# A sixth rounded up, 19 weight pieces in place of 17, down products by block, and new engine orders in a one-layer perceiver kernel

## The chip, the cores and the metric

The kernel runs on the 8 cores of one Trainium2 chip, one batch element per core, with no traffic between cores. The metric is the device time of the slowest core in microseconds. Of the version before there are three runs: 104.38, 104.43 and 103.33 us, median 104.38.

## The reference, cut to what matters

```python
x = x + autocorr_attention(layernorm(x), ctx[:64])      # projections, FFT correlation, top 4 shifts, Wo
x = x + norm_attention(layernorm(x))                    # q/|q| * sum(k/|k| * v), W_out
x = x + fp4_ffn(layernorm(x))

def fp4_quant_dequant(x):                               # along blocks of 16 of the last dimension
    scale = maximum(max(abs(xb)) / 6.0, 1e-12)
    q = GRID[searchsorted(MID, abs(xb / scale))] * sign(xb) * scale
    # GRID 0 .5 1 1.5 2 3 4 6, MID .25 .75 1.25 1.75 2.5 3.5 5

def fp4_ffn(x):                                         # x 64 x 512, w_gate and w_up 1408 x 512, w_down 512 x 1408
    h = silu(Q(x) @ Q(w_gate).T) * (Q(x) @ Q(w_up).T)   # Q is fp4_quant_dequant
    return Q(h) @ Q(w_down).T
```

All three FFN weights are quantized on the chip, in float32, on every call. That is 2.16 million weights per core and most of the vector work.

## The kernel before

The 64 tokens of a core are folded so that 128 partitions hold two halves of the 512 columns. The attention parts are a chain of small products and small vector operations. The FFN weights come as **pieces** into a ring of 8 slots (`raw`, slot = piece mod 8). A full piece is 128 x 1024 float32 (512 KB): pieces 0 to 10 hold a 128-row tile of w_gate and the same tile of w_up, pieces 11 to 15 two of the eleven 128-column blocks of w_down, and piece 16 (128 x 512) the last block, split so that its transposed form lies on 64 partitions. "Half piece" below means one of 128 x 512.

Each piece u goes through these steps, which the order tables name by a letter and the piece's number:
- R (DVE): largest magnitude of each block of 16, into PSUM. C (DVE): times 1/6 and at least 1e-12, into `scl` in SBUF. V (DVE): reciprocal of `scl` into PSUM. Z (DVE): that times -(1 - 2^-24) into `rcp` in SBUF.
- N (POOL): piece times `rcp`, in place.
- A (ACT): square of the piece into `va` in PSUM. S and T (DVE): add and subtract a large number that depends on the square, which rounds to the fp4 grid. For four pieces (`POOL_ROUND`: 0, 3, 7, 12) POOL does S and T, on a table `vb` that ACT makes in two operations (A and B).
- W (POOL): times `scl`.
- t (PE): transposes of four 128 x 128 tiles into a PSUM bank, two t per full piece (t0 ... t33). t (ACT): the copy of the bank to `wgu` or `wd`.

Every engine is in order. `PE_ORDER`, `ACT_ORDER`, `DVE_ORDER`, `POOL_ORDER` and `LOADS` are written-out lists, and an engine waits at its next entry until the semaphores of that entry are there. The rings add waits: C(u) needs W(u-4), V(u) needs N(u-3), a load into a slot needs the transposes of the piece 8 before. All loads are issued by SP, in the order of `LOADS`.

Other names: kk and vv are the key and value products of the second attention (weights Wkk, Wvv), with kf the sum of squares after them; kn0 to kn4 (DVE) the reciprocal root of that sum, ending in `rkind`; qT the query product (Wqq); kvT the small product with `rkind`; aT (DVE) the operand for z, the product with W_out; r c v n s d m (DVE) with a (ACT) quantize the tokens (index 0) and the four chunks of h (index 1 to 4); xq the transpose of the quantized tokens; g, u, hT, dn the products and transposes of the FFN by `CHUNKS` of the hidden dimension (512, 512, 256, 128 columns); out the last addition. `fill10` are ten products of zeros on PE.

## Time and profile before

| | before |
|---|---|
| median of three runs | 104.38 us |
| lowest, highest | 103.33, 104.43 us |
| the profiled execution's own time | 103.62 us |
| its span on the slowest core (core 0) | 101.4 us |
| spans of the eight cores | 101.4, 99.1, 99.3, 100.1, 100.1, 100.1, 99.5, 100.5 us |
| busy on core 0 | DVE 82.5, POOL 80.4, PE 78.6, ACT 54.6 us |

The page is of core 0. The span runs from the first to the last instruction, 2.2 us less than the execution's own time. Rows of a timeline merge neighbours of one kind ("x2"), and an operation's end overlaps the next one's start by about 0.1 us, so start-to-start distances are a little shorter than durations.

### The profile page before, as it was taken

How to read it: one execution, taken by the hardware profiler on the slowest of the kernel's cores; microseconds unless marked ns; L12 is line 12 of the kernel's file. 1: busy time of each engine (PE TensorE's matmuls, PEld its weight loads, DVE VectorE, ACT ScalarE, POOL GpSimd, SP SyncE). 2: the span in 40 equal slices, each digit the busy share in tenths (PEclk: the TensorE clock that was granted, in tenths of full speed). 3: DMA queues.
4: the chain of work that ended last, by engine and by line, in shares of the span. 5: the costliest groups of instructions: out<-in, count | busy, mean ns of one | idle time of the engine just before them, and what ended most of it. 6: DMA issues, size and time to landing. Idle time of an engine off the chain costs nothing.

```text
span 101.4 us, 1757 instructions; the slowest of 8 cores (99.1 to 101.4 us)
## 1 busy us (share of the span) xinstructions
PE 78.6 (78%) x593; PEld 53.8 (53%) x593; DVE 82.5 (81%) x186; ACT 54.6 (54%) x102; POOL 80.4 (79%) x47
## 2 busy tenths in 40 slices
...
GB/s 19 291 228 274 288 308 317 334 320 367 318 307 317 346 314 333 297 331 363 349 90 3 163 44 0 152 205 335 38 3 0 0 0 6 0 0 0 0 0 52
DMA packets 4475, 18.04 MB, mean 178 GB/s; under 512 B 626, under 2 KB 1139, under 8 KB 3443
## 3 DMA queue, kind: packets, MB, share of 16 engines
...
q8 instruction: 4, 0.07, 0.3%
...
## 4 chain that ended last, share of the span: by engine, by line
DVE 28%; PE 24%; POOL 18%; DMA 11%; issue 10%; SPq 4%; ACT 2%; DVEq 0%
PE bank L808 14%; DMA raw<-in_w_gate_up 11%; POOL raw L408 9%; DVE own L563 6%; DVE raw L574 6%; POOL raw L392 5%; PE bank L827 4%; PE last_bank L808 4%; DVE own L603 3%; SPq L375 2%; POOL raw L396 2%; POOL raw L400 2%; DVE raw L577 2%; DVE scl L566 1%; SPq L363 1%
## 5 line engine op out<-in xcount | busy, mean ns | idle before, releaser
L392 POOL TENSOR_TENSOR raw<-raw,rcp 128x1024 f32<-128x1024 f32 (+1 forms) x17 | 32.0, 1883 | 9.5 <-DVE rcp L607 9.5
L408 POOL TENSOR_TENSOR raw<-raw,scl 128x1024 f32<-128x1024 f32 (+1 forms) x17 | 31.9, 1885 | 3.5 <-DVE raw L577 3.3
L563 DVE TENSOR_REDUCE own<-raw 128x64 f32<-128x1024 f32 (+1 forms) x17 | 20.0, 1180 | 6.4 <-DMA raw<-in_w_gate_up 6.3
L827 PE MATMUL bank<-early_sb,raw 128*128 128x128 f32 (+1 forms) x136 | 20.4, 289 | 3.0 <-ACT wgu L414 1.8
L827 PEld LDWEIGHTS bank<-early_sb,raw 128*128 128x128 f32 (+1 forms) x136 | 15.3, 144 | 7.0 <-issue 4.2
L513 ACT ACTIVATE va<-raw 128x1024 f32<-128x1024 f32 (+1 forms) x13 | 12.8, 988 | 7.7 <-DVE raw L577 4.7
L574 DVE SCALAR_TENSOR_TENSOR raw<-va,raw 128x1024 f32<-128x1024 f32 (+1 forms) x13 | 15.2, 1173 | 0.6 <-ACT va L513 0.6
L577 DVE SCALAR_TENSOR_TENSOR raw<-va,raw 128x1024 f32<-128x1024 f32 (+1 forms) x13 | 15.2, 1171 | 0.0
L414 ACT ACTIVATE wgu<-bank 128x512 f32<-128x512 f32 x22 | 11.9, 594 | 1.4 <-PE bank L827 1.4
L808 PE MATMUL bank<-wgu,xqT 128*64 128x256 f32 (+2 forms) x128 | 11.7, 336 | 0.0
L808 PEld LDWEIGHTS bank<-wgu,xqT 128*64 128x64 f32 x128 | 7.7, 145 | 3.8 <-issue 1.8
L603 DVE RECIPROCAL own<-scl 128x64 f32<-128x64 f32 (+1 forms) x17 | 9.1, 537 | 0.1
L396 POOL TENSOR_TENSOR raw<-raw,vb 128x1024 f32<-128x1024 f32 x4 | 8.5, 2126 | 0.8 <-ACT vb L507 0.6
L400 POOL TENSOR_TENSOR raw<-vb,raw 128x1024 f32<-128x1024 bf16 x4 | 8.6, 2144 | 0.2
L502 ACT ACTIVATE vb<-raw 128x1024 bf16<-128x1024 f32 x4 | 4.2, 1054 | 7.5 <-POOL raw L392 7.5
L888 PE MATMUL last_bank<-stats,early_sb 128*128 128x6 f32 x6 | 1.4, 299 | 8.0 <-DMA early_sb<-in_early 6.7
L414 ACT ACTIVATE wd<-bank 128x512 f32<-128x512 f32 (+1 forms) x12 | 6.6, 591 | 1.1 <-PE bank L827 1.1
L808 PE MATMUL bank<-bias_sb,pick_sb 1*64 1x256 f32 x28 | 6.0, 532 | 0.0
L808 PE MATMUL last_bank<-wd,hT 128*64 128x256 f32 (+1 forms) x48 | 6.0, 387 | 0.0
L888 PEld LDWEIGHTS last_bank<-stats,early_sb 128*128 128x128 f32 x6 | 1.1, 229 | 8.7 <-DMA early_sb<-in_early 7.0
L878 PE MATMUL bank<-idle 128*128 128x128 f32 x20 | 4.6, 429 | 1.0 <-POOL idle L387 1.0
L507 ACT ACTIVATE vb<-vb,late_sb 128x1024 bf16<-128x1024 bf16 x4 | 4.6, 1146 | 0.8 <-DMA late_sb<-in_late 0.6
...
## 6 DMA issues: line engine op xcount, KB each, us to landing
...
wk<-in_Wk SPq DMA_DIRECT2D x1, 1024.0 KB, 12.0
wq<-in_Wq SPq DMA_DIRECT2D x1, 1024.0 KB, 15.9
wv<-in_Wv SPq DMA_DIRECT2D x1, 1024.0 KB, 20.8
wo<-in_Wo SPq DMA_DIRECT2D x1, 1024.0 KB, 23.1
wk<-in_Wkk SPq DMA_DIRECT2D x1, 1024.0 KB, 11.4
wv<-in_Wvv SPq DMA_DIRECT2D x1, 1024.0 KB, 12.2
```

Of the source, the lines that this page charges most:

```text
L392: pool.tensor_tensor(blocks(piece(i)), blocks(piece(i)), per_block(rcp[:, i % NI, :], i), ALU.mult).then_inc(s["pool_norm"], 1)
L396: pool.tensor_tensor(piece(i), piece(i), vb[:, 0:piece_width(i)], ALU.add).then_inc(s["pool_shift"], 1)
L400: pool.tensor_tensor(piece(i), vb[:, 0:piece_width(i)], piece(i), ALU.subtract).then_inc(s["pool_round"], 1)
L408: pool.tensor_tensor(blocks(piece(i)), blocks(piece(i)), per_block(scl[:, i % NS, :], i), ALU.mult).then_inc(s["pool_w"], 1)
L414: return act.activation(dst, src, ACT.Copy)
L513: act.activation(va[:, 0:piece_width(i)], piece(i), ACT.Square, scale=BEND)\
L563: return mark(dve.tensor_reduce(dst, blocks(data), AX_X, ALU.max, apply_absolute_value=True))
L574: return mark(dve.scalar_tensor_tensor(data, bend, GRID, data, ALU.add, ALU.add))
L577: return dve.scalar_tensor_tensor(data, bend, GRID, data, ALU.add, ALU.subtract)
L603: step["V", i] = mark(dve.reciprocal(largest_of, sc))
L808: ins = pe.matmul(dst[rows(h), 0:w], left, right(h), start=start, stop=stop)
L827: ins = pe.transpose(dst[0:n, j * P:(j + 1) * P], src, ident)
```

## The change

1. The sixth in C is rounded up (`SIXTH`, the float32 after 1/6), V writes the reciprocal straight into `rcp`, and Z is gone: 17 DVE operations of 128 x 64 less. For the tokens and for h, n is a plain `tensor_tensor` in place of a `scalar_tensor_tensor`.
2. `PIECES` is a list of 19: the split block of w_down (half), blocks 8 and 9 (half each), the 11 gate/up tiles (full), blocks 0-1, 2-3, 4-5 (full), blocks 6 and 7 (half each). The elements are the same; 14 full and 5 half pieces stand in place of 16 full and 1 half. A half piece other than the split one has a single t, so there are still 34. `POOL_ROUND` is (3, 6, 10, 15), all full pieces.
3. dn is issued by block of w_down (dn0 ... dn10), each waiting for its own block's copy, in place of by chunk.
4. All five order tables are new. `fill10` stands behind t17 in place of ahead of everything.

```diff
-TOWARDS_ZERO = float(np.float32(1.0) - np.float32(2.0 ** -24))
+SIXTH = float(np.nextafter(np.float32(1.0 / 6.0), np.float32(1.0)))
...
-NU = NPAIR + (NFT + 1) // 2
+ONES = 6
+PIECES = [("split", NFT - 1), ("one", 8), ("one", 9)] + [("gate_up", u) for u in range(NPAIR)]
+PIECES += [("two", 0), ("two", 2), ("two", 4), ("one", 6), ("one", 7)]
+NU = len(PIECES)
...
-POOL_ROUND = (0, 3, 7, 12)
+POOL_ROUND = (3, 6, 10, 15)
...
-                return mark(dve.tensor_scalar(dst, src, 1.0 / 6.0, 1e-12, ALU.mult, ALU.max))
+                return mark(dve.tensor_scalar(dst, src, SIXTH, 1e-12, ALU.mult, ALU.max))
...
-                return dve.scalar_tensor_tensor(blocks(data), blocks(data), -TOWARDS_ZERO,
-                                                spread(inverse, inverse.shape[1], QB), ALU.mult, ALU.mult)
+                return dve.tensor_tensor(blocks(data), blocks(data), spread(inverse, inverse.shape[1], QB), ALU.mult)
...
-                        dve.wait_ge(s["dve_rcp"], i - 1)
+                        seen(step["C", i - 2])
...
-                    step["V", i] = mark(dve.reciprocal(largest_of, sc))
-                elif st == "Z":
-
-                    seen(step["V", i])
-                    dve.tensor_scalar(inv, largest_of, -TOWARDS_ZERO, None, ALU.mult)\
-                        .then_inc(s["dve_rcp"], 1)
+                    dve.reciprocal(inv, sc).then_inc(s["dve_rcp"], 1)
...
-                    last = NPAIR + (a + 2 * w - 1) // (2 * P)
-                    pe.wait_ge(s["act_wt"], 2 * (last + 1))
-                    pe.wait_ge(s["act_hT"], i + 1)
+                    pe.wait_ge(s["act_wt"], block_parts(i))
+                    pe.wait_ge(s["act_hT"], c + 1)
```

The loads, on SP from its start to the one of Wqq. In the version before:

```order
L363 DMA raw<-in_w_gate_up 128x1024 x3
L375 DMA x_sb<-in_x 128x256
L375 DMA late_sb<-in_late 128x581
L375 DMA early_sb<-in_early 128x384
L375 DMA ctx_sb<-in_ctx 128x256
L363 DMA raw<-in_w_gate_up 128x1024
L369 DMA bias_sb<-in_biases 1x3584
```

And in the changed one:

```order
L389 DMA raw<-in_w_down_split 128x512
L389 DMA raw<-in_w_down_one 128x512
L401 DMA bqc<-in_bq_attn 128x4
L401 DMA x_sb<-in_x 128x256
L395 DMA bias_sb<-in_biases 1x3584
L396 DMA pick_sb<-in_pick 1x128
L389 DMA raw<-in_w_down_one 128x512
L401 DMA early_sb<-in_early 128x384
L389 DMA raw<-in_w_gate_up 128x1024
```

Ahead of x stand two pieces of 256 KB where three of 512 KB stood. Further down, Wkk has piece 11 between it and Wvv in the changed list, and Wqq follows Wvv directly.

On DVE, from kn4 (`rkind`) past aT to the reciprocal of the next piece. Before, with V11 as the last RECIPROCAL of 128x64:

```order
L751 TENSOR_TENSOR rkind<-late_sb,rk 128x2
L574 SCALAR_TENSOR_TENSOR raw<-va,raw 128x1024
L758 SCALAR_TENSOR_TENSOR aT<-bank3,bqc,kvc 128x64 x2
L758 SCALAR_TENSOR_TENSOR aT<-bank1,bqc,kvc 128x64 x2
L577 SCALAR_TENSOR_TENSOR raw<-va,raw 128x1024
L550 RECIPROCAL rq<-sd 128x1
L566 TENSOR_SCALAR scl<-own 128x64
L553 SCALAR_TENSOR_TENSOR own<-last_bank,rq 128x1
L563 TENSOR_REDUCE own<-raw 128x64
L555 SCALAR_TENSOR_TENSOR own<-own,rq 128x1
L603 RECIPROCAL own<-scl 128x64
```

And in the changed one, with V12 as that RECIPROCAL:

```order
L770 TENSOR_TENSOR rkind<-late_sb,rk 128x2
L598 SCALAR_TENSOR_TENSOR raw<-va,raw 128x1024
L777 SCALAR_TENSOR_TENSOR aT<-bank3,bqc,kvc 128x64 x2
L777 SCALAR_TENSOR_TENSOR aT<-bank0,bqc,kvc 128x64 x2
L602 SCALAR_TENSOR_TENSOR raw<-va,raw 128x1024
L588 TENSOR_REDUCE own<-raw 128x64
L575 RECIPROCAL rq<-sd 128x1
L591 TENSOR_SCALAR scl<-own 128x64
L578 SCALAR_TENSOR_TENSOR own<-last_bank,rq 128x1
L627 RECIPROCAL rcp<-scl 128x64
```

The sequence is nearly the same, S, aT, T, R, C, V, but it now handles piece 12 in place of piece 11, and R of the piece stands behind T.

On PE, the end. Before, with the last pieces' transposes (raw), chunk products dn2 and dn3 (wd):

```order
L827 MATMUL bank3<-early_sb,raw 128x128 x4
L808 MATMUL last_bank<-wd,hT 64x256 x8
L827 MATMUL bank2<-early_sb,h_sb 128x128
L827 MATMUL bank3<-early_sb,raw 64x128 x4
L827 MATMUL bank0<-early_sb,raw 64x128 x4
L827 MATMUL bank1<-early_sb,h_sb 64x128
L808 MATMUL last_bank<-wd,hT 64x256 x8
```

And in the changed one, where the last row is dn10 (four) and dn7 (two):

```order
L846 MATMUL bank3<-early_sb,h_sb 64x128
L846 MATMUL bank0<-early_sb,raw 128x128 x4
L827 MATMUL last_bank<-wd,hT 64x256 x6
L846 MATMUL bank1<-early_sb,raw 128x128 x4
L827 MATMUL last_bank<-wd,hT 64x256 x6
```

Behind the last transposes stand six down products in place of eight, and one transpose set in place of two, with the transpose of h ahead of them.

## Rows read from the trace of the kernel before

**Rows 1.** The page, part 1: busy us, share of the span, instructions.
```profile
PE 78.6 (78%) x593; PEld 53.8 (53%) x593; DVE 82.5 (81%) x186; ACT 54.6 (54%) x102; POOL 80.4 (79%) x47
```
**Rows 2.** Groups by line and form, POOL: busy us, mean ns; idle us before, releaser.
```profile
L392 POOL TENSOR_TENSOR raw<-raw,rcp 128x1024 f32<-128x1024 f32 x16 | 30.9, 1934 | 9.5 <-DVE rcp L607 9.5
L408 POOL TENSOR_TENSOR raw<-raw,scl 128x1024 f32<-128x1024 f32 x16 | 30.8, 1936 | 2.2 <-DVE raw L577 2.0
```
**Rows 3.** Timeline of POOL: start us, duration us, operation; idle before.
```profile
7.76 1.93 POOL L392 TENSOR_TENSOR raw<-raw,rcp 128x1024 f32<-128x1024 f32 x1 [6.81 <-DVE rcp L607]
...
53.40 2.15 POOL L400 TENSOR_TENSOR raw<-vb,raw 128x1024 f32<-128x1024 bf16 x1
55.63 1.94 POOL L408 TENSOR_TENSOR raw<-raw,scl 128x1024 f32<-128x1024 f32 x1
57.52 1.94 POOL L392 TENSOR_TENSOR raw<-raw,rcp 128x1024 f32<-128x1024 f32 x1
...
93.73 1.06 POOL L408 TENSOR_TENSOR raw<-raw,scl 128x512 f32<-128x512 f32 x1 [1.26 <-DVE raw L577]
```
**Rows 4.** The chain of waits, its end: start us, us, what.
```profile
95.56 1.24 PE bank L827 x10
96.80 2.05 PE last_bank L808 x16
...
98.87 0.43 DVE out_sb L782
```
**Rows 5.** Timeline of DVE, as in rows 3.
```profile
5.33 1.23 DVE L563 TENSOR_REDUCE own<-raw 128x64 f32<-128x1024 f32 x1 [5.33 <-DMA raw<-in_w_gate_up]
...
15.50 1.23 DVE L563 TENSOR_REDUCE own<-raw 128x64 f32<-128x1024 f32 x1 [0.99 <-DMA raw<-in_w_gate_up]
...
43.28 0.54 DVE L672 TENSOR_SCALAR xn<-bank,mv,own 128x256 f32<-128x256 f32 x1
...
53.53 0.16 DVE L550 RECIPROCAL rk<-sd 128x1 f32<-128x1 f32 x1 [2.13 <-ACT sd L417]
...
55.83 1.75 DVE L751 TENSOR_TENSOR rkind<-late_sb,rk 128x2 f32<-128x2 f32 x1
...
58.64 0.84 DVE L758 SCALAR_TENSOR_TENSOR aT<-bank,bqc,kvc 128x64 f32<-128x64 f32 x4
...
95.34 0.22 DVE L647 TENSOR_TENSOR h_sb<-h_sb,own 128x64 f32<-128x64 f32 x1
```
**Rows 6.** Groups by line and form, DVE and ACT, columns as in rows 2.
```profile
L574 DVE SCALAR_TENSOR_TENSOR raw<-va,raw 128x1024 f32<-128x1024 f32 x12 | 14.6, 1214 | 0.6 <-ACT va L513 0.6
...
L603 DVE RECIPROCAL own<-scl 128x64 f32<-128x64 f32 x16 | 8.8, 552 | 0.1
L607 DVE TENSOR_SCALAR rcp<-own 128x64 f32<-128x64 f32 x16 | 3.4, 216 | 0.1
...
L574 DVE SCALAR_TENSOR_TENSOR raw<-va,raw 128x512 f32<-128x512 f32 x1 | 0.7, 679 | 0.0
...
L513 ACT ACTIVATE va<-raw 128x512 f32<-128x512 f32 x1 | 0.6, 602 | 1.0 <-POOL raw L392 1.0
```
**Rows 7.** Windows: length us, mean PE clock, DMA share, GB/s.
```profile
5.00:10.00 5.00, 1.00 0.89 248
...
40.00:45.00 5.00, 0.62 0.98 313
```
**Rows 8.** Timeline of SP: the issue of Wvv.
```profile
32.68 0.33 SPq L375 DMA_DIRECT2D wv<-in_Wvv  x1
```
**Rows 9.** Transfers by line: KB each, us from issue to landing.
```profile
wv<-in_Wvv SPq DMA_DIRECT2D x1, 1024.0 KB, 12.2
```
**Rows 10.** Timeline of PE: kk, then vv.
```profile
46.81 3.68 PE L808 MATMUL bank<-wk,xT 128*64 128x256 f32 x16
50.28 2.48 PE L808 MATMUL bank<-wv,xT 128*64 128x256 f32 x16
```
**Rows 11.** Timeline of DVE on core 6: its `rkind`.
```profile
54.01 0.15 DVE L751 TENSOR_TENSOR rkind<-late_sb,rk 128x2 f32<-128x2 f32 x1
```

More of the change, by code:

```diff
@@ L103, with piece_width, parts_of, parts_until @@
 NPAIR = NFT
-NU = NPAIR + (NFT + 1) // 2
+ONES = 6
+PIECES = [("split", NFT - 1), ("one", 8), ("one", 9)] + [("gate_up", u) for u in range(NPAIR)]
+PIECES += [("two", 0), ("two", 2), ("two", 4), ("one", 6), ("one", 7)]
+NU = len(PIECES)
 JOB = 2 * D
 NRAW = 8
-def piece_width(u):
-    return JOB if u < NU - 1 else D
+def piece_width(i):
+    return JOB if PIECES[i][0] in ("gate_up", "two") else D
+PARTS = [(i, part) for i in range(NU) for part in range(1 if PIECES[i][0] == "one" else 2)]
+def parts_of(kind, j):
+    return 1 + max(n for n, (i, _) in enumerate(PARTS) if PIECES[i] == (kind, j))
+def parts_until(i):
+    return sum(u <= i for u, _ in PARTS)
+def block_parts(j):
+    return parts_of("split", j) if j == NFT - 1 else parts_of("one", j) if j >= ONES else parts_of("two", j - j % 2)
 def rows(h):
@@ L163 @@
-    o0 o1 Z6 T4 R7 R8 C7 S5 statsb0 T5 statsb1 C8 V7 lnb0 Z7 lnb1 lnb2 V8 lnb3 Z8 lnb4 R9 S6 C9 T6 V9 R10 Z9 S8
-    C10 T8 kn0 V10 kn1 kv kn2 Z10 kn3 R11 kn4 S9 aT0 aT1 T9 qn0 C11 qn1 R12 qn2 V11 qn3 Z11 z statsc0 S10
-    statsc1 T10 lnc0 lnc1 C12 lnc2 lnc3 V12 lnc4 Z12 r0 c0 v0 n0 R13 s0 C13 d0 V13 m0 Z13 R14 S11 C14 T11 V14
-    R15 S13 Z14 u0 C15 r1 V15 c1 T13 Z15 v1 R16 u1 n1 r2 S14 s1 T14 C16 d1 c2 m1 v2 V16 u2 n2 S15 Z16 T15 u3 s2
-    d2 m2 r3 S16 c3 r4 v3 n3 T16 s3 c4 d3 v4 n4 m3 s4 d4 m4 out
+    R0 C0 R1 V0 statsa0 C1 R2 V1 S0 T0 C2 R3 C3 V2 V3 statsa1 S1 T1 lna0 R4 lna1 C4 V4 S2 lna2 lna3 T2 lna4 R5
@@ new lines @@
+    C5 V5 S4 T4 R6 prod0 prod1 C6 spec0 V6 spec1 R7 topk0 topi0 topk1 topi1 topi2 C7 topw0 topw1 topw2 topw3 V7
+    S5 o0 o1 T5 R8 R9 S7 C8 statsb0 V8 C9 statsb1 V9 lnb0 lnb1 lnb2 lnb3 lnb4 R10 T7 C10 R11 S8 V10 T8 C11 kn0
+    kn1 kv kn2 kn3 V11 kn4 S9 aT0 aT1 T9 R12 qn0 C12 qn1 V12 qn2 S11 qn3 z statsc0 T11 statsc1 R13 lnc0 lnc1
+    lnc2 lnc3 C13 lnc4 r0 c0 V13 v0 n0 S12 s0 d0 m0 R14 T12 C14 R15 V14 C15 S13 V15 T13 R16 C16 u0 V16 r1 S14 c1
+    T14 v1 R17 n1 u1 S16 r2 s1 c2 d1 v2 m1 u2 n2 T16 r3 s2 C17 c3 u3 v3 d2 n3 m2 V17 s3 r4 R18 d3 C18 c4 m3 v4
```

84 lines of the change are left out of this document (43 added, 41 removed).

## Prediction

> **What bounds the kernel now.** I read the page's busy shares first: DVE 82.5 us and POOL 80.4 us of a span of 101.4 [rows 1]. Neither is full, yet together they leave little room, because each piece passes from DVE to POOL to ACT to DVE and back to POOL. The groups by form say where POOL's idle time lies: 9.5 us ahead of N, put down to the reciprocals, and 2.2 ahead of full W, put down to DVE's rounding [rows 2]. POOL's timeline splits the 9.5: 6.8 of them pass before the first N starts at 7.76. The last W ends at 93.73 + 1.06 = 94.8 [rows 3]. POOL's work in between is 80.4 less the memsets (under 0.5), so 80.0, and the idle time in the stream is 94.8 - 7.8 - 80.0 = 7.0. Last I read the end of the chain: 4.1 us go from the last W to the last addition at 98.87, for two sets of transposes, a transpose of h and 16 matmul records of down products [rows 4]; from there to the end of the span it is 2.5. So time = start of POOL + its work + its gaps + the tail, and a saving on DVE counts only where POOL waits for it.
>
> **Part 1, Z removed.** 17 operations of 216 ns are 3.7 us of DVE [rows 6]. V now writes SBUF in place of PSUM, a form that the trace has only for one element per partition (0.16 us at 53.53 [rows 5]); I price V at its 552 ns [rows 6] and bound it in the rivals. The new sixth is another constant, and n has the same elements as before: nothing for both. POOL's work is untouched by this part.
>
> **Part 2, 19 pieces.** Four halves replace two whole pieces. A rounding step of 128x512 takes 679 ns, where half of 1214 is 607, so 0.07 more [rows 6]; for R, V, S and T of four pieces that is 1.1 us, with two more C at about 0.2 each 1.5. DVE nets about 2.2 us less. On POOL a half takes 1.06 [rows 3] where half of 1.93 is 0.97: 8 operations x 0.1 = 0.8 more, 80.8 in all. A faster POOL is not on offer; all gain must come from start, gaps or tail.
>
> **The start.** Piece 0 has 0.26 MB less ahead of its landing, about 1 us at 248 GB/s [rows 7]: R0 at 4.3 where it was 5.33 [rows 5]. On top of it R0 and R1 are halves, so the first N starts at about 6.2, 1.5 us earlier. But V2 stands behind R3, and piece 3, a full one, has 1.2 MB less ahead of it than the piece whose landing ended a wait at 15.50 [rows 5]; at 248 to 313 GB/s [rows 7] it lands at 10.7 to 11.7. The third N can't start before about 12.5. I get POOL 0.5 to 1 us later at equal work near 18 us than now. The early start is worth nothing; what counts is the next place where POOL waits.
>
> **The middle.** That place is V12. DVE is in order, and V12 stands behind aT, T9, R12 and C12. aT needs the second attention's chain, which I walk from its layer norm. Before, that norm (the 0.54 us operation at 43.28) ended at 43.8 [rows 5]. DVE has ahead of it as much R, V and rounding as before within 1 us, but no Z (8 x 0.2), and the weights of q and v come 0.26 MB, so 0.8 us, sooner; I take 40.9, between 40 and 42. In PE's order a transpose set (t7) is gone between it and kk, where 3.0 us passed (43.8 to 46.81), so kk starts 1.4 to 3 us behind it: 42.3 to 44, I take 42.5. At 3.68 us [rows 10] kk ends at 46.2. Wvv landed at 32.68 + 12.2 = 44.9 [rows 8, 9] and has 0.26 MB more ahead of it now (piece 11): 45.7, just hidden. vv at 2.48 [rows 10] ends at 48.7. From vv's end to aT it took 58.64 - 52.76 = 5.9 [rows 5, 10]. Two transpose sets (t8, t9; four of the ten that take 1.24 [rows 4] are 0.5 each) have left that stretch of PE, and DVE has no R between kv and `rkind` any more: 4.9, so aT at 53.6. Wqq follows Wvv by 1.05 MB, 3.4 us at 313 GB/s, so it lands at 49.1, 0.4 behind vv's end; kf runs in that gap, so the query products lose nothing or up to 0.4: aT at 53.6 to 54.0, I take 53.8.
>
> Behind aT come its 0.84, T9 1.2, R12 1.2, C12 0.2 and V12 0.55 [rows 5, 6], less 0.1 per overlap: N12 starts at 57.5. POOL would be ready sooner. Its work ahead of N12 is 15 full and 6 half operations and five shift operations: 15 x 1.89 (55.63 to 57.52) + 6 x 1.06 + 5 x 2.2 (53.40 to 55.63) [rows 3] = 45.7, and 6.2 + 45.7 + 3.3 of early waits is 55.2. So POOL stands idle for 2.3 us ahead of N12, and from there the end follows without the start.
>
> **The end.** Behind it come N12 to N18, W9 to W18, T10, S15 and T15: 13 x 1.89 + 4 x 1.06 + 3 x 2.2 = 35.4. DVE's remaining 20 or so long operations fit beside that with some 4 us to spare, so I add nothing for it but the last two pieces. W17 waits for A17, S17 and T17 (0.60 + 2 x 0.68 [rows 6] = 2.0 behind N17, of which N18 fills 1.06), and W18 for the last chunk's three token steps (0.22 each [rows 5]), S18 and T18, which is 0.9 more than W17 fills. That is 0.9 + 1.1 = 2.0. W18 ends at 57.5 + 35.4 + 2.0 = 94.9, where the last W ended at 94.8. The tail is one transpose set (0.5), six down products (2.05 for eight [rows 4], so 1.5) under which the copy hides, and 0.2 for two hand-overs: 2.2 in place of 4.1. The addition starts at 97.1 where it was 98.87: 1.8 us less.
>
> `fill10` costs nothing: PE waits there for W10, whose turn on POOL comes 7 us behind N12's. At its old place PE had nothing to do either.
>
> **The sum.** POOL's end +0.1, tail -1.9: 1.8 us off the profiled execution's 103.62, so 101.8. That execution is 0.76 below the median of the three runs, 104.38; against the median it is 102.6.
>
> **Rivals.**
> 1. *The middle is no bound.* If norm, landings and query products come some 2 us sooner than my walk (cores 1 to 7 are 1 to 2 us ahead of the profiled core at the end of this span), N12 starts when POOL is ready, 55.2, and all of the 2.3 goes: 100.3. For it: `rkind` took 1.75 on core 0 and 0.15 on core 6 [rows 5, 11], so part of the 5.9 is luck. Against: Wqq's landing at 49.1 doesn't come sooner when an engine does.
> 2. *The gain is eaten by waits that I walked past.* Five margins of V ahead of N are under half a microsecond in my walk. Before, single waits of this kind add up to several of the 7.0. One to two more microseconds give 103.6 to 104.6.
> 3. *Slower: V waits for POOL.* `rkind` has two SBUF inputs and nearly no work (128x2), yet lasted until 57.58, when POOL's W, begun at 55.63, was over at 57.57 [rows 3, 5]; on core 6, at 0.15, it did not wait. The new V reads `scl` and writes `rcp`, both SBUF. If it too must wait for POOL's running operation, that is half of 1.93 at a busy share of 79%, 0.8 us for each of 19: 14 us on DVE, which has 101.4 - 82.5 = 19 idle, 9 of them at the two ends. So some 5 to 9 us are left over: 108 to 112. It decides from 0.3 us per V on. Against: the small reciprocal of `rk` at 53.53, from SBUF to SBUF, took 0.16 while POOL's T of 53.40 ran [rows 3, 5].
> 4. *The second attention comes no earlier.* Then kn0 stays at 53.53 [rows 5] in place of 49.5, V12 comes 4 us later and the end with it: 106.6. Up to kn0 at 51 some gain stays. Against: no step ahead of it became longer.
>
> The Trainium skill (SBUF — State Buffer, section on the two separate sides) says that VectorE and GpSimd share a port pair as an exclusive lock, taken for the whole instruction by a VectorE operation with two SBUF inputs or in a two-port mode, and that the loser blocks. By that rule the `rkind` rows agree to 0.01 us. Whether the reciprocal of 128x64 runs in a two-port mode no run here shows yet; by the rule with that mode the time is rival 3's, without it the sum's.
>
> **How the numbers follow.** The forecast, 101.6 to 103.3, has 0.44; rival 1, down to 100.3, 0.14; rival 2 0.27; rival 3 0.06; rival 4 with smaller forms of it 0.09. The first two are faster by over 1% (under 103.3), rival 2 mostly within 1%, with a little of the forecast's edge. About 1% is what a measurement of this kernel can tell from no change. So faster 0.57, within 1% 0.27, slower 0.16. Range 100.2 to 105.0: it leaves out rivals 3 and most of 4.
>
> **What would show it.** Z gone and 128x64 reciprocals still near 0.55 us (rival 3 if some are over 1); first N near 6.2 but the third not before 12.5; `rkind` under 0.3; N12 near 57.5 with an idle stretch of 2 us ahead of it put down to V; last W near 95; 2.2 us from it to the addition. The forecast is wrong if N12 starts before 56 or after 59, or if POOL gaps behind N12 add up to more than 3 us.

## The result, and the profile after

| | before | after |
|---|---|---|
| median | 104.41 us | 106.36 us |
| lowest, highest of 10 runs each | 103.33, 104.67 | 105.62, 108.36 |
| ratio, 95% interval | | 1.0198 [1.0152, 1.0243] |
| the profiled execution, its span | 103.62, 101.4 us | 106.2, 104.0 us |
| busy on the page's core | DVE 82.5, POOL 80.4, PE 78.6, ACT 54.6 | DVE 80.0, POOL 80.9, PE 80.7, ACT 55.2 |

The change made the kernel 2.0% slower, where the prediction said 102.6 in a range of 100.2 to 105.0. The page of after is of core 3. First its busy shares, which answer to [rows 1]:

```profile
PE 80.7 (78%) x593; PEld 53.8 (52%) x593; DVE 80.0 (77%) x179; ACT 55.2 (53%) x104; POOL 80.9 (78%) x51
```

DVE fell by 2.5 us and POOL rose by 0.5, as the parts of the change add up. So the loss lies in waits. The spans of the cores, in the view of cores of after:

```profile
core 0: 100.2 us, clock 0.983
core 1: 102.5 us, clock 0.933
core 2: 100.1 us, clock 0.983
core 3: 104.0 us, clock 0.913
core 4: 103.7 us, clock 0.913
```

Of before, core 0 took 101.4 and the other seven 99.1 to 100.5. The best cores of after (100.1) are thus no better than the usual core of before, and the worst are 3.9 us behind them. The groups by form of POOL, core 3, which answer to [rows 2]:

```profile
L418 POOL TENSOR_TENSOR raw<-raw,rcp 128x1024 f32<-128x1024 f32 x14 | 27.0, 1933 | 1.3 <-DVE rcp L627 1.3
L434 POOL TENSOR_TENSOR raw<-raw,scl 128x1024 f32<-128x1024 f32 x14 | 27.0, 1934 | 2.5 <-DVE raw L602 2.4
L422 POOL TENSOR_TENSOR raw<-raw,vb 128x1024 f32<-128x1024 f32 x4 | 8.5, 2133 | 2.1 <-ACT vb L533 2.1
L434 POOL TENSOR_TENSOR raw<-raw,scl 128x512 f32<-128x512 f32 x5 | 5.3, 1058 | 2.4 <-DVE raw L602 2.4
L418 POOL TENSOR_TENSOR raw<-raw,rcp 128x512 f32<-128x512 f32 x5 | 5.2, 1058 | 9.0 <-DVE rcp L627 9.0
```

A full operation still takes 1933 ns and a half one 1058, as the prediction had it. The timeline of POOL on core 3, which answers to [rows 3], says where the waits are (first N, third N, S10, N12, W12, W17, W18):

```profile
5.69 1.06 POOL L418 TENSOR_TENSOR raw<-raw,rcp 128x512 f32<-128x512 f32 x1 [4.75 <-DVE rcp L627]
...
13.37 2.95 POOL L418 TENSOR_TENSOR raw<-raw,rcp 128x512 f32<-128x512 f32 x2 [1.59 <-DVE rcp L627]
...
56.03 2.13 POOL L422 TENSOR_TENSOR raw<-raw,vb 128x1024 f32<-128x1024 f32 x1 [2.14 <-ACT vb L533]
58.82 1.93 POOL L418 TENSOR_TENSOR raw<-raw,rcp 128x1024 f32<-128x1024 f32 x1 [0.66 <-DVE rcp L627]
...
72.94 1.93 POOL L434 TENSOR_TENSOR raw<-raw,scl 128x1024 f32<-128x1024 f32 x1 [2.39 <-DVE raw L602]
...
95.85 1.06 POOL L434 TENSOR_TENSOR raw<-raw,scl 128x512 f32<-128x512 f32 x1 [1.15 <-DVE raw L602]
97.99 1.06 POOL L434 TENSOR_TENSOR raw<-raw,scl 128x512 f32<-128x512 f32 x1 [1.09 <-DVE raw L602]
```

The last W ends at 97.99 + 1.06 = 99.05, where [rows 3] had 94.8. The end of the chain of waits, which answers to [rows 4]:

```profile
99.20 0.63 PE bank L846 x4
99.82 1.62 PE last_bank L827 x12
```

The last addition starts at 101.46, 2.4 us behind the last W, where it took 4.1. On DVE (core 3), which answers to [rows 5]:

```profile
50.42 0.16 DVE L575 RECIPROCAL rk<-sd 128x1 f32<-128x1 f32 x1 [2.33 <-ACT sd L443]
...
51.78 0.10 DVE L770 TENSOR_TENSOR rkind<-late_sb,rk 128x2 f32<-128x2 f32 x1
...
54.53 0.96 DVE L777 SCALAR_TENSOR_TENSOR aT<-bank,bqc,kvc 128x64 f32<-128x64 f32 x4 [1.52 <-ACT kvc L440]
...
62.05 0.48 DVE L791 SCALAR_TENSOR_TENSOR x_sb<-bank,rq,x_sb 128x256 f32<-128x256 f32 x1 [2.07 <-PE bank L827]
```

The last row is new: DVE stands for 2.07 us at the addition of z, because z on PE took 3.68 us. Two windows of PE on core 3, then the same on core 0 (length us, PE busy, granted clock, DMA share, GB/s):

```profile
56.00:58.00 2.00, 2.00 (x22) 0.50 0.31 57
58.00:60.00 2.00, 2.00 (x10) 0.50 0.54 205
```

```profile
56.00:58.00 2.00, 2.00 (x21) 1.00 0.52 195
58.00:60.00 2.00, 1.28 (x14) 1.00 0.50 158
```

The product z itself, first on core 3, then on core 0:

```profile
58.32 3.68 PE L827 MATMUL bank<-wout,aT 128*64 128x256 f32 x16
```

```profile
55.36 1.95 PE L827 MATMUL bank<-wout,aT 128*64 128x256 f32 x16
```

Core 3 ran at 1.2 GHz from about 55 to 62 us, core 0 at 2.4 GHz, both with the same instructions. From the timelines of all cores of after (start of kn0, length of z, start of z's addition, end of the last W, start of the last addition):

| core | kn0 | z | addition of z | last W ends | last addition |
|---|---|---|---|---|---|
| 0 | 48.55 | 1.95 | 58.48 | 95.25 | 97.67 |
| 1 | 48.63 | 3.43 | 60.45 | 97.48 | 99.89 |
| 2 | 48.62 | 1.95 | 58.31 | 95.11 | 97.52 |
| 3 | 50.42 | 3.68 | 62.05 | 99.05 | 101.46 |
| 4 | 50.08 | 3.68 | 61.73 | 98.72 | 101.13 |
| 5 | 50.02 | 1.95 | 59.72 | 96.49 | 98.91 |
| 6 | 50.16 | 1.95 | 59.87 | 96.81 | 99.23 |
| 7 | 49.24 | 1.95 | 58.96 | 95.74 | 98.15 |

Of before: kn0 51.28 to 53.53, z 1.95 on all eight, its addition 60.31 to 62.75, last addition 96.50 to 98.87, with core 0 last in each. Between the addition of z and the last addition lie 36.1 to 36.3 us on every core of before, and 39.2 to 39.4 on every core of after. That stretch, the whole kernel's last two fifths, in windows with all engines (busy us of PE, PEld, DVE, ACT, POOL; then clock, DMA share, GB/s). Before, core 0:

```profile
62.75:98.87 36.12, 31.39 (x282) 22.05 (x280) 31.62 (x79) 24.15 (x47) 27.72 (x16) 0.95 0.15 52
```

After, core 0:

```profile
58.48:97.67 39.19, 32.44 (x293) 22.21 (x291) 32.90 (x78) 24.17 (x48) 33.92 (x20) 1.00 0.17 55
```

POOL has 6.2 us more left to do when z is added, and DVE 1.3 more although Z is gone.

In some executions of most versions the cores of a die show a lower clock and the time is longer: medians, ratios and mean spans below leave those executions out, except for e4, which had no others, and the traces of e1, e2, e4, e6, e7 and e16 are of such executions.

### The profile page after: what moved, and what is told of

Read it like the earlier page. It is cut to its first block, busy times and chain, and to the rows that moved or that the text cites. A ratio compares the mean times of both kernels' runs of the same rounds, so it can differ in the third digit from the quotient of the medians.

```text
span 104.0 us, 1772 instructions; the slowest of 8 cores (100.1 to 104.0 us)
## 1 busy us (share of the span) xinstructions
PE 80.7 (78%) x593; PEld 53.8 (52%) x593; DVE 80.0 (77%) x179; ACT 55.2 (53%) x104; POOL 80.9 (78%) x51
## 4 chain that ended last, share of the span: by engine, by line
POOL 35%; PE 31%; DVE 9%; DMA 7%; ACT 6%; issue 5%; SPq 3%; DVEq 0%
POOL raw L434 14%; POOL raw L418 13%; PE bank L827 11%; PE bank L846 7%; DMA raw<-in_w_gate_up 7%; POOL raw L426 4%; POOL raw L422 4%; PE last_bank L827 4%; PE bank L956 4%; PE bank L897 3%; ACT wgu L440 3%; DVE own L588 2%; ACT va L539 2%; DVE raw L598 2%; DVE rcp L627 1%
## 5 line engine op out<-in xcount | busy, mean ns | idle before, releaser
L846 PE MATMUL bank<-early_sb,raw 128*128 128x128 f32 (+1 forms) x136 | 22.7, 309 | 5.8 <-POOL raw L434 4.6
L846 PEld LDWEIGHTS bank<-early_sb,raw 128*128 128x128 f32 (+1 forms) x136 | 16.6, 154 | 12.4 <-issue 7.5
L539 ACT ACTIVATE va<-raw 128x1024 f32<-128x1024 f32 (+1 forms) x15 | 13.3, 886 | 15.7 <-POOL raw L418 8.0
L440 ACT ACTIVATE wgu<-bank 128x512 f32<-128x512 f32 x22 | 12.6, 592 | 6.8 <-PE bank L846 6.6
L827 PE MATMUL bank<-wgu,xqT 128*64 128x256 f32 (+2 forms) x128 | 10.7, 317 | 0.1
L627 DVE RECIPROCAL rcp<-scl 128x64 f32<-128x64 f32 (+1 forms) x19 | 9.1, 485 | 0.2
L827 PEld LDWEIGHTS bank<-wgu,xqT 128*64 128x64 f32 x128 | 7.2, 137 | 3.0 <-issue 1.0
L827 PE MATMUL last_bank<-wd,hT 128*64 128x256 f32 (+1 forms) x48 | 6.7, 393 | 0.0
L897 PE MATMUL bank<-idle 128*128 128x128 f32 x20 | 3.4, 346 | 1.9 <-ACT wgu L440 1.9
```

The lines of the kernel that those rows point to most:

```text
L440: return act.activation(dst, src, ACT.Copy)
L539: act.activation(va[:, 0:piece_width(i)], piece(i), ACT.Square, scale=BEND)\
L627: dve.reciprocal(inv, sc).then_inc(s["dve_rcp"], 1)
L827: ins = pe.matmul(dst[rows(h), 0:w], left, right(h), start=start, stop=stop)
L846: ins = pe.transpose(dst[0:n, j * P:(j + 1) * P], src, ident)
```

## The experiments

Two figures are given for the runs: the ratio to the kernel before on the same chip, or, where too few runs gave none, the median in us; and the mean span over cores and runs, "cores 101.4 / 100.1", with that of the kernel before behind the stroke. The second is steadier, since a run's time is that of its slowest core. For the changed kernel the mean over cores and runs is 102.4.

### TensorE's clock in the query products

**e1: t8 and t9 back.** The changed kernel, with the two transpose sets between the query products, as before had them; ACT's copies follow.

```diff
-    ... st1 t8 bkk xT bvv kk vv kf qT0 qT1 kvT bo t9 qn t10 z
+    ... st1 bkk xT bvv kk vv kf t8 qT0 t9 qT1 kvT bo qn t10 z
```

> The changed kernel with one thing put back: the two transpose sets t8 and t9 stand again behind kf and between the two query products on PE (and their copies on ACT to match), as before the change. Theory A (the loss is TensorE's clock: with those sets gone, some cores fall to 1.2 GHz while z, the W_out product, runs, and the slowest of eight cores counts): the granted clock stays 1.00 from 50 to 64 us on all cores, z takes 1.95 in place of 3.68 us, the slowest core's span is near 101 in place of 104, the time 103.0 to 104.5, level with the kernel before or up to 1% under it. Theory B (the loss is in the new order of DVE, ACT and POOL around S10 and V12, whatever the clock): the span stays 103 to 104.5 and the time 1.5 to 2.5% over before.

Measured: ratio 1.0106 [1.0012, 1.0200], cores 101.4 / 100.1. PE on core 3 at the stretch shown above:

```profile
56.00:58.00 2.00, 2.00 (x20) 1.00 0.00 0
58.00:60.00 2.00, 1.98 (x18) 1.00 0.00 0
```

z took 1.95 us on all eight cores, and W12's wait was 0.46. It has a price of its own: from kn0 to the last addition core 0 took 49.7 us, where in the changed kernel it took 49.1 without the fall and 51.0 with it (core 3). The clock is the cause of the slow z. That the whole ratio halves is less sure: the intervals overlap, and later runs that kept this edit came to 1.013 to 1.022 on other chips.

**e2: products of zeros there instead.** Four behind each half of the query products, in place of transposes.

```diff
-    ... kf qT0 qT1 kvT bo t9
+    ... kf qT0 fill4 qT1 fill4 kvT bo t9
```

> The changed kernel with four products of zeros between the two query products on PE and four behind them, nothing moved. They add 8 x 0.26 = 2 us at half clock or 1 us at full clock to the chain to aT. Theory A: the clock stays at 1.00 through z on all cores, so the 1.7 us of z are saved and about 1 us is paid: time 104.5 to 106, a little under the changed kernel. Theory B: only the cost shows, 107 to 108.

Measured: 106.79 (one run), cores 103.1 / 100.1. z took 3.68 on one core (3) and 1.95 on seven. The eight products lengthen kn0 to aT from 4.1 to 5.9 us on those seven (9.9 on core 3), and S10 waits 3.9 in place of 2.1. One profile of eight cores doesn't say whether zeros help against the fall; they cost every core 1.8 us, about what the fall costs the cores that it strikes.

**e3: B10 ahead of the query's copies.**

```diff
-    qT0 A10 kvT qT1 B10 t9 bo
+    qT0 A10 B10 kvT qT1 t9 bo
```

> The changed kernel with B10 on ACT ahead of the copy of kvT and the squares of qT1. In the changed kernel's trace POOL's S10 waits 2.1 us for B10, and N12 then 0.7 for V12. Theory A: V12 sets N12's start either way, so the 2.1 us only move from S10 to N12 and the time stays within 0.5% of the changed kernel (1.015 to 1.025 of before). Theory B: B10 is the wait that counts, and 1 to 2 us are won (1.00 to 1.01).

Measured: 106.35 (two runs), cores 102.4 / 100.1. S10's wait fell from 2.14 to 1.04 or nothing, N12's rose from 0.66 to 2.0 to 2.2: N12 had been held by V12 all along. z took 3.1 to 3.7 on cores 0, 2, 5 and 7 here, on 1, 3 and 4 in the profile of after. So which core falls is not fixed.

**e5: the converse on the kernel before.** t8 ahead of the transpose of xn, t9 behind bo.

```diff
-    ... t7 xT bkk bvv kk vv kf t8 qT0 t9 qT1 kvT bo qn t10
+    ... t7 t8 xT bkk bvv kk vv kf qT0 qT1 kvT bo t9 qn t10
```

> The kernel before, with only the places of two transpose sets changed as the changed kernel has them: on PE t8 stands ahead of the second attention's transpose in place of behind kf, and t9 behind bo in place of between the query products' halves; ACT's copies follow. So the query products stand without transposes between them. Theory A (TensorE's clock falls during query products that stand bare): on some of the eight cores the granted clock falls to 0.50 between 54 and 64 us, z takes about 3.5 us there in place of 1.95, and those cores end 1.5 to 2 us later; the ratio to the kernel before is 1.00 to 1.015. Rival B (the fall belongs to something else of the changed kernel, such as its earlier or shorter idle stretches on PE): z stays at 1.95 on all eight cores and the time is within 0.3% of the kernel before or a little lower.

Measured: 107.98 (two runs), cores 103.9 / 100.3. z took 3.68 on cores 2, 3 and 4, where before has 1.95 everywhere; PE on core 3, busy without a break:

```profile
58.00:60.00 2.00, 2.00 (x8) 0.50 0.00 0
60.00:62.00 2.00, 2.00 (x22) 0.50 0.16 37
```

The rest of the loss is a wait that I had not foreseen, on every core. On DVE, core 0:

```profile
62.07 1.23 DVE L563 TENSOR_REDUCE own<-raw 128x64 f32<-128x1024 f32 x1 [1.99 <-DMA raw<-in_w_down]
```

R12's load goes into the slot of piece 4, whose second set is t9: t9 starts at 58.09 where it was 55.44, the load follows it, and z's addition stands behind R12. In the changed order t9 is of piece 5, which is not yet wanted then.

**e8: sixteen products of zeros ahead of kk.** On e1, in two idle stretches of PE.

```diff
-    by y st1 bkk xT
+    by y fill6 st1 fill10 bkk xT
```

> The changed kernel with t8 and t9 put back between the query products, and sixteen 128x128 products of zeros on PE in the two idle stretches ahead of the second attention's key product (six ahead of st1, ten behind it). In the changed kernel the granted clock fell to 0.50 on all cores at 41.7 to 42 us, for 3.4 us on three or four cores and for 6.8 us on the others, and kn0 came at 48.6 on the former and at 50.0 to 50.4 on the latter. Theory A (idle stretches of PE bring the fall): clock 1.00 from 40 to 49 on all cores, kk and vv 3.9 us together, kn0 at 47.5 to 48.6, aT 1 to 2 us sooner, the end up to 1.5 us: 0.995 to 1.00 of before. Rival B (the landings of Wvv and Wqq set kn0 and aT): the clock is high but vv waits for its load, kn0 not before 48.5, aT at most 0.5 us sooner than on the best cores, and the spread between cores shrinks: 1.00 to 1.01. Rival C (the fall comes all the same, later, since only its place moves): no gain.

Measured: 105.85 (two runs), cores 102.4 / 100.3. kk and vv run at the full clock and kn0 comes at 47.5 to 48.7 on all cores. But the fall comes later, rival C: at z, on every core, though the transposes are there. And a third level shows. Core 1:

```profile
44.00:48.00 4.00, 4.00 (x40) 1.00 0.98 320
...
56.00:60.00 4.00, 4.00 (x22) 0.50 0.00 0
...
70.00:80.00 10.00, 10.00 (x74) 0.81 0.09 31
```

**e15: fill10 back at the start.** On e1.

```diff
-    st0 t0 ctx bk t1 ... t17 fill10 t18
+    fill10 st0 t0 ctx bk t1 ... t17 t18
```

> The changed kernel with t8 and t9 back between the query products (1.0106), and fill10 back ahead of everything on PE, as in the kernel before. Theory A (the prediction's term: fill10 costs nothing at its new place, and does nothing): within 0.4% of 1.0106. Rival B (its new place keeps TensorE's clock up in the FFN): the granted clock falls to 0.50 somewhere between 64 and 76 us on most cores, as before's did at 70 to 73, and the mean of the cores is 0.3 us or more longer. Rival C (it stands in the way of t18 and xq at its new place): the mean core is 0.3 us or more shorter.

Measured: ratio 1.0216 [1.0151, 1.0281], cores 102.0 / 101.4. The granted clock is below 1.00 at 68 to 72 us on all cores (0.50 to 0.91), and on five at 10 to 20 us as well, where e1 had 1.00 on all eight in both. But from the addition of z to the last one it is 39.2 us as in e1 on six cores (40.0 on cores 4 and 5, at a clock of 0.81 towards the end). The ratio is above e1's and the cores' mean excess (0.7 against 1.3 us) below it, so which rival holds stays open; in the stretch itself the new place gives and costs nothing.

### The waits of POOL behind aT

**e6: V12 ahead.** On e1, with B10 early as in e3, and on DVE:

```diff
-    S9 aT0 aT1 T9 R12 qn0 C12 qn1 V12 qn2 S11
+    S9 R12 C12 aT0 aT1 V12 T9 qn0 qn1 qn2 S11
```

> The changed kernel with t8 and t9 put back between the query products (as in the run before this one that did only that, ratio 1.0106), and two moves ahead of N12: B10 on ACT ahead of the copy of kvT in place of behind qT1, and on DVE R12 and C12 ahead of aT and V12 right behind it in place of behind T9, R12 and C12. Theory A (N12, and the end with it, is held only by V12's place): S10 follows N11 at once, N12 starts 2.5 to 3 us sooner, and the end too: 0.98 to 0.99 of the kernel before. Theory B (behind aT, DVE is busy without a break until about 90 us, so that POOL's earlier start turns into waits for DVE): only DVE's 1.5 to 1.8 us of idle time ahead of aT can be won; N12 starts 2.5 us sooner but W12 or later W wait 1 us or more longer in sum; 0.995 to 1.00 of before. Rival C: R12 waits for its load or C12 for W8 and delays aT: no gain, 1.01.

Measured: ratio 1.0206 [1.0122, 1.029], cores 102.4 / 100.3. N12 no longer waits, and W12's wait has grown from 0.47. POOL, core 0:

```profile
55.44 1.94 POOL L418 TENSOR_TENSOR raw<-raw,rcp 128x1024 f32<-128x1024 f32 x1
...
69.34 1.94 POOL L434 TENSOR_TENSOR raw<-raw,scl 128x1024 f32<-128x1024 f32 x1 [2.16 <-DVE raw L602]
```

The 39.2 us behind the addition of z stay on six cores, and on cores 2 and 3 it is 39.9, at a clock of 0.81: theory B.

**e11: T12 ahead too.** On e6.

```diff
-    S12 s0 d0 m0 R14 T12 C14
+    S12 T12 s0 d0 m0 R14 C14
```

> The run with R12, C12 and V12 ahead of aT, with one more move: on DVE T12 directly behind S12 in place of behind the tokens' last three steps and R14. In every run so far the changed order took 39.2 us from the addition of z to the last addition, whatever came ahead of it, and the order of before 36.1. Theory A (that stretch is DVE's work from the addition of z to T12, 10.9 us, then POOL's 23.7 us of work behind W12 without a gap but for W17 and W18, and the tail): W12 starts 2 us sooner, and the 39.2 become 37.2 to 38.0: 1.00 to 1.01 where it was 1.02. Theory B (DVE is as full as POOL there, so the wait only moves): W12's wait of 2.16 vanishes, waits of about the same sum appear ahead of later N or W, and the 39.2 stay within 0.4: ratio unchanged.

Measured: ratio 1.0175 [1.0105, 1.0245], cores 102.1 / 100.1. W12's wait is gone, and N14 waits for V14 instead, core 2:

```profile
67.59 1.94 POOL L434 TENSOR_TENSOR raw<-raw,scl 128x1024 f32<-128x1024 f32 x1
71.84 3.83 POOL L418 TENSOR_TENSOR raw<-raw,rcp 128x1024 f32<-128x1024 f32 x2 [2.31 <-DVE rcp L627]
```

39.4 us again.

**e16: V14 ahead too.** On e11.

```diff
-    S12 T12 s0 d0 m0 R14 C14 R15 V14 C15
+    S12 R14 C14 V14 T12 s0 d0 m0 R15 C15
```

> The run with T12 directly behind S12 (1.0175; there N14 waited 2.3 us for V14), with one more move on DVE: R14, C14 and V14 ahead of T12 and of the tokens' last three steps, and R15 behind those. In every run of the changed order N14 starts 12.8 to 12.9 us behind the addition of z, and from there POOL works 21.8 us with 2.2 us of waits. Theory A (that distance, DVE's work from the addition of z to V14, carries the end): N14 starts 10.5 to 11.5 us behind the addition of z, and the 39.2 us to the last addition become 37 to 38.2. Theory B (DVE's total behind the addition counts, not which step stands first): the wait turns up ahead of W12, N15 or a later one, or the tokens come so late that the last steps wait for them: 39.0 or more.

Measured: 105.52 (one run), cores 103.0 / 101.4. The wait splits into 1.85 ahead of W12 and 1.52 ahead of N15 (core 1), and the stretch is 40.4 to 40.7 us on six cores and 41.5 on cores 4 and 5, again at 0.81. Three orders of the same steps give 39.2, 39.4 and 40.4 or more. DVE has hardly any idle time there, so what one step gains another loses. Windows of DVE alone (length, busy, clock, DMA share, GB/s), after, core 0:

```profile
60.00:65.00 5.00, 4.79 (x15) 1.00 0.83 277
65.00:70.00 5.00, 4.93 (x8) 1.00 0.31 83
70.00:75.00 5.00, 4.89 (x8) 1.00 0.01 2
```

### The tail

**e7: a full W behind the last N.** On e1, POOL and DVE; PE and ACT in an order that fits.

```diff
-    W15 W16 N17 N18 W17 W18
+    W15 N17 N18 W16 W17 W18
...
-    V17 s3 r4 R18 d3 C18 c4 m3 v4 V18 n4 S17 T17
+    V17 R18 C18 V18 s3 r4 d3 c4 m3 v4 n4 S17 T17
```

> The changed kernel with t8 and t9 put back between the query products, and the end in another order: on POOL N17 and N18 ahead of W16, so that a full W fills the time in which W17 waits for its rounding; on DVE R18, C18 and V18 directly behind V17; on PE and ACT the last steps in an order that fits (a4, hT3 and A18 ahead of W16's transposes, dn10 ahead of the last set). Theory A (the waits of 1.15 and 1.09 us ahead of W17 and W18 are set by POOL's order alone): both nearly vanish, at most 0.5 us of wait appears ahead of N17 or N18, the last addition comes 1.3 to 2 us sooner: 0.99 to 1.00 of the kernel before where without this edit it was 1.011. Theory B (DVE is the engine that is full at the end): N17 waits 1 us or more for V17, and under 0.5 us is won.

Measured: ratio 1.0132 [1.0037, 1.0227], cores 102.1 / 100.3. The waits ahead of W17 and W18 fell from 2.2 to 0.7, and the last W ends 35.7 us behind the addition of z in place of 36.8. But from it to the last addition it takes 3.7 in place of 2.4 (4.7 on cores 4 and 5, at 0.81), because W16's two transpose sets and dn4 and dn5 now lie behind it on PE. Neither theory had that.

**e10: parts 1 and 3 alone on the kernel before.**

```diff
-    a2 dn0 t28 t29 hT1 t30 t31 dn1 a3 a4 hT2 t32 t33 hT3 dn2 dn3
+    a2 dn0 dn1 dn2 dn3 t28 t29 hT1 dn4 dn5 dn6 dn7 t30 t31 a3 a4 hT2 dn8 dn9 t32 t33 hT3 dn10
```

> Parts 1 and 3 alone on the kernel before: its 17 pieces, its loads and its orders, without Z (which by itself gave 1.006 in an earlier run), and the down products by block. On PE dn0 to dn3 stand where the first chunk's stood, dn4 to dn7 behind hT1 in place of behind t31, dn8 and dn9 ahead of the last two transpose sets, and only dn10 behind them. Theory A (the prediction's term for the tail is right by itself): the last W ends where it did, within 0.3 us on equal cores, and from there to the last addition it takes 2.7 to 3.3 us in place of 4.1: ratio 0.985 to 0.995 of the kernel before. Rival B (the tail is set by the last chunk's token steps on DVE, which end 0.8 us behind the last W, and not by the products): under 0.5 us is won: 0.995 to 1.005.

Measured: ratio 1.0224 [1.0182, 1.0267], cores 102.5 / 100.1. PE, core 0:

```profile
90.40 1.95 PE L822 MATMUL last_bank<-wd,hT 128*64 128x256 f32 x16 [0.89 <-ACT hT L435]
92.28 1.09 PE L841 MATMUL bank<-early_sb,raw 128*128 128x128 f32 x8
93.82 0.30 PE L841 MATMUL bank<-early_sb,h_sb 128*128 128x128 f32 x1 [0.45 <-ACT wd L435]
...
97.64 1.08 PE L822 MATMUL last_bank<-wd,hT 64*64 64x256 f32 x8 [0.87 <-ACT hT L435]
```

dn4 to dn7 wait for a copy, t30 and t31 wait behind them, and ACT's square of the fourth chunk behind their copies. From the last W it takes 6.4 us.

**e14: the same, with the products at their old places.**

```diff
-    hT1 dn4 dn5 dn6 dn7 t30 t31 a3 a4 hT2 dn8 dn9 t32 t33 hT3 dn10
+    hT1 t30 t31 dn4 dn5 dn6 dn7 a3 a4 hT2 t32 t33 hT3 dn8 dn9 dn10
```

> As the run with parts 1 and 3 alone (1.0224), but with the down products at the places of before: dn4 to dn7 behind t31, dn8, dn9 and dn10 behind hT3, so that only Z is gone and each product waits for its own block. That run took 6.4 us from the last W to the last addition where before takes 4.1. Theory A (the loss was PE's order: dn4 to dn7 wait for hT1's copy, and the transposes behind them, the copies and the fourth chunk's square wait with them): 4.1 us again, ratio 0.995 to 1.008, as without Z alone. Rival B (issuing by block costs something itself, as more waits on PE): 1.015 or more.

Measured: ratio 0.9922 [0.9871, 0.9973], cores 100.7 / 101.4. The tail is 4.1 us again on cores 4 and 5 (95.32 against 91.25 on core 5); on the other six, where the granted clock was 0.81 from 80 us on, it is 5.5. In e10 it was 6.4 on all eight at a clock of 1.00, so e10's loss was its order, and issuing by block costs nothing that shows. PE, core 5, works through it without a break:

```profile
90.06 1.95 PE L822 MATMUL last_bank<-wd,hT 128*64 128x256 f32 x16
91.94 0.33 PE L841 MATMUL bank<-early_sb,h_sb 128*128 128x128 f32 x1
92.11 1.04 PE L841 MATMUL bank<-early_sb,raw 128*64 128x128 f32 x8
92.98 0.27 PE L841 MATMUL bank<-early_sb,h_sb 128*64 128x128 f32 x1
93.18 2.10 PE L822 MATMUL last_bank<-wd,hT 128*64 128x256 f32 x16
```

This is the one version whose interval lies below the kernel before.

### Part 1, Z

**e4: Z removed from the kernel before**, V into `rcp`, the new sixth, nothing else.

```diff
-    R0 C0 V0 Z0 R1 C1 V1 Z1 ...
+    R0 C0 V0 R1 C1 V1 ...
```

> The kernel before with part 1 alone: the sixth rounded up, Z gone, V writing the SBUF tile directly; pieces, orders and down products as before. By the prediction's price DVE loses 17 operations, 2.2 to 3.7 us of its busy time, V keeps 0.55 us, and what of it reaches the end is what POOL waited for: 0.5 to 2.0 us faster (102.4 to 103.9). If V waited for POOL's operations (rival 3), it would be slower; the changed kernel's trace already shows V at 0.54 us.

Measured: ratio 1.0062 [1.0000, 1.0123], cores 100.2 / 100.5. e14, which has the same vector work, came to 0.992. Together they put part 1 on the old orders between 1.3% faster and 1.2% slower, and say no more than that.

**e12: Z back in the changed order.** On e1, a DVE copy of 128x64 behind each V.

```diff
-    dve.reciprocal(inv, sc).then_inc(s["dve_rcp"], 1)
+    dve.reciprocal(largest_of, sc); dve.tensor_scalar(inv, largest_of, 1.0, None, ALU.mult)   # V, Z
```

> The changed kernel with t8 and t9 back between the query products (1.0106), and with V writing PSUM and a DVE operation of 128x64 behind each V that copies it to rcp in SBUF: 19 operations of about 0.2 us, 3.9 us of DVE, as Z was, so part 1 is undone. Theory A (POOL carries the stretch behind the addition of z, and ahead of it the landings and PE do, so that DVE's share is free): 0 to 0.6 us slower than without them. Theory B (DVE is full from 55 to 90 us, so that what stands behind the addition of z counts): the eight operations there add 1.5 us or more; the 39.2 us become 40.7, the ratio 1.025.

Measured: 109.26 (two runs), cores 104.4 / 100.1. The cores' excess over before is 4.3 us, where e1 has 1.3 and e11, on the same chip, 2.0: 2.3 to 3.0 more, of the 4.1 put in. Only 0.5 of it lies behind the addition of z (39.7 us), the rest ahead. So part 1 is worth about 2.3 us or more in the changed order, and the other parts together lose more than that.

### A version meant to beat both

**e13:** e14's vector work, 18 pieces, the split block first and two halves last; orders of before, shifted.

```diff
-PIECES = [("split", NFT - 1), ("one", 8), ("one", 9)] + [("gate_up", u) for u in range(NPAIR)]
-PIECES += [("two", 0), ("two", 2), ("two", 4), ("one", 6), ("one", 7)]
+PIECES = [("split", NFT - 1)] + [("gate_up", u) for u in range(NPAIR)]
+PIECES += [("two", 0), ("two", 2), ("two", 4), ("two", 6), ("one", 8), ("one", 9)]
```

> A version meant to beat both: the kernel before with its orders kept, and of the change only what the runs speak for. Without Z; the split block of w_down as a first piece of 128x512, and blocks 8 and 9 as two pieces of 128x512 at the end, so 18 pieces (every other piece and its steps keep their places, numbers shifted by one); x loaded behind three pieces as before; at the end one transpose set of 128x128 behind the last W in place of two, down products by block with only dn9 and dn10 behind the last transposes, and T17 directly behind S17. Theory A (what counts is how much of DVE's and POOL's work is left when z is added, and PE's work behind the last W): half a piece less, 2.1 us of POOL's work, is left behind the addition of z, which itself comes 0 to 1 us later; the 36.1 us from it to the last addition become 34.3 to 35.3: ratio 0.980 to 0.997. Theory B (the early half piece only pushes everything ahead of the addition of z later by its 2.1 us of POOL's and 2.5 of DVE's time): addition of z 1.5 to 2 us later, ratio 1.00 to 1.01.

Measured: ratio 0.9983 [0.9938, 1.0028], cores 101.1 / 101.4. Both theories were half right. With less left over, the stretch behind the addition of z is shorter, core 0:

```profile
61.00:96.32 35.32, 30.69 (x274) 21.43 (x273) 29.49 (x73) 22.88 (x45) 26.90 (x16) 0.95 0.15 46
```

35.1 to 35.3 us on all cores in place of 36.1. The last W even ends 1.9 us sooner (30.2 behind the addition of z on core 0, where before had 32.0), but the tail grows from 4.1 to 5.2, since PE has dn4 to dn10 and the last transposes still ahead of it then. And z is added at 61.0 to 64.3, where e14, on the same chip, had 59.2 to 62.7: what the early piece saves behind z is paid ahead of it.

## Why the prediction was wrong

**The walk was near for a core whose clock holds.** Its numbers beside the eight cores of after: end of the norm 40.9, got 41.3 to 42.1. kn0 49.5, got 48.6 to 50.4, mean 49.5. aT 53.8, got 52.7 to 54.5. The third N not before 12.5, got 12.3 to 13.6. `rkind` under 0.3: 0.10 on cores 3 to 6, where POOL stood idle, but 1.14 to 1.49 on the other four. Last W 94.9, got 95.1 to 95.7 on cores 0, 2 and 7. The tail 2.2, got 2.4.

**The step that failed first is "The addition starts at 97.1 where it was 98.87".** The 97.1 is what a core does on which all goes by the walk; 98.87 was the slowest of eight. On the other seven cores of before the last addition started at 96.5 to 97.9, mean 97.2. Core for core the walk forecast no gain, and the 1.8 us were the distance of the slowest core from a usual one. Rival 1 has the numbers for it (cores 1 to 7 are 1 to 2 us ahead), but uses them only to ask whether the middle goes away. The page's core of after missed the walk by 101.46 - 97.1 = 4.4 us, which add up so: 0.9 to kn0 (50.42 against 49.5); 1.5 that even core 0 took longer from there (49.1 against 47.6: N12 0.6, W12's wait 0.5, W17's and W18's 0.2, the tail 0.2); and 1.9 that core 3 took longer from kn0 than core 0, the clock. The prediction had said that it is wrong if POOL's gaps behind N12 add up to more than 3 us. On core 3 they are 4.8 (2.39 ahead of W12, 0.18, 1.15 and 1.09), where the sum had 2.0. S12 and T12 stand behind the addition of z on DVE, so the slow z makes them late and W12 waits for them. Core 0, where W12 waits 0.47, has 2.7 in sum.

**Nothing in the prediction had TensorE's clock.** "Two transpose sets have left that stretch of PE: 4.9" was booked as a gain, and on kn0 to aT it was one (4.1 to 4.3 us against 4.9 to 5.2 before). But without them the clock fell behind it on three cores (1, 3 and 4), and x_sb's addition came 1.9 to 2.1 us later on each: core 3's aT to addition is 7.5 us, core 0's 5.6. The profiled run's time is that of such a core. e1 and e5 show the link from both sides: with transposes between the products z took 1.95 on all cores of e1, e6, e11, e12 and e15, and of before, e4, e10 and e14; with none between, 3.1 to 3.7 on three or four of eight in after, e3 and e5. They are no full cover: e7, e13 and e16 have one such core each, and e8 eight. In after's other runs the slowest core always has a mean clock of 0.87 to 0.93, and the cores at 0.98 took 100.3 us in the mean; that fits, but a mean clock doesn't say where in the span it fell.

**"From there the end follows" held, but from another place.** N12 started at 57.2 on core 0 and 58.8 on core 3. The prediction took V12 for the last point at which POOL is held, and e6 shows that it holds nothing: with N12's and S10's waits gone the end stays. What holds the end is the addition of z. From it DVE works nearly without idle time to V14, on core 0 of after 12.8 us (N14 starts at 71.3); from there POOL has 21.8 us of work and 2.2 of waits; then the tail, 2.4. That is the 39.2. Before, core 0, the same three are 9.15 us (to N13 at 71.90, which had waited 1.91), 22.9 with waits, and 4.1: 36.1. The first leg is longer because two more R and one more T stand in it, less two Z (3 x 1.2 - 2 x 0.2 = 3.2 of the 3.7). So the term "13 x 1.89 + 4 x 1.06 + 3 x 2.2 = 35.4" was right as a sum of work, and no gain, because the earlier chain had only moved in front of work that before had already done by then: 33.9 us of POOL's against 27.7.

**The early margins.** Rival 2 named them, at 1 to 2 us. S10's wait for B10 (0.95 to 2.15) was one that I walked past: B10 stands behind qT1 on ACT. It makes 2.8 us of waits ahead of N12 on core 3 with N12's own, where 2.3 was forecast. By e3 and e6 it cost nothing.

**Part 1 and rival 3.** V from SBUF to SBUF took 537 ns in the mean for 128x64, no more than the 552 into PSUM, and waited for nothing; rival 3 is dead. The groups by form of DVE, core 3, which answer to [rows 6]:

```profile
L627 DVE RECIPROCAL rcp<-scl 128x64 f32<-128x64 f32 x14 | 7.5, 537 | 0.2
```

By the rule of the Trainium skill (SBUF — State Buffer, section on the two separate sides) the reciprocal then doesn't run in a mode that takes the shared port; the trace agrees with that half, and `rkind`, with two SBUF inputs, still waits for POOL where it falls inside an operation. It can wait through two of them: on core 6 of e1 it took 3.02 us, from 50.30 to 53.32, while POOL ran one operation until 51.41 and the next, without a gap, until 53.32.

**Part 3.** The tail's 1.7 us less is real in after. By e10, e14 and e7 it is PE's order and the work behind the last W that make it, not the issue by block.

**fill10.** "Costs nothing" held behind the addition of z (e15). At 68 to 72 us the clock is 1.00 on four cores of after and 0.57 to 0.90 on the other four, where e15, without it there, has 0.50 to 0.91 on all: what clock it keeps up is of no use in the time.

**What stays open.** How much of the 2.0% is the clock and how much the stretch behind z: e1 alone says half, and its interval is wide. The two profiled executions give a rough split for the mean core, whose last addition came 1.8 us later (99.2 against 97.4). Three slow z at about 2.0 us each are 0.7 of it. The other 1.1 is the stretch behind z, 3.1 longer, less 2.0 by which z would have been added sooner without the fall. What makes one core fall and another not was not found. Nor was the reason why on some cores (core 0 of before, core 2 of e1) the second attention's norm ends at 43.8 or 44.7 and not near 42, which makes them the slowest there. Parts 2 and 4 were not run by themselves.
